# The expert stage of a small ViT tower on one core: each array half sums its own blocks, and whole layers of neighbouring tiles alternate

## The chip, the cores and the metric

The kernel runs on one core of a Trainium2 chip. The metric is the device time of one execution in microseconds; less is better. The kernel before takes 239.02 us (median of 3 runs, 238.78 to 239.74).

## The reference, cut to what matters

Four images are cut into 196 patches each (784 tokens of 192 numbers). After a quantised patch embedding and one attention block, a router picks two of 16 experts for every token, and each expert is a two-layer network with an exact gelu between the layers:

```python
h = _L0_tok_ref(x, L0_tok_w, L0_tok_b)                      # 4 x 196 x 192
h = h + _L0_attn_ref(_layernorm(h), ...)                    # 12 heads of 16
x = _layernorm(h)
logits = jnp.einsum('bld,ed->ble', x, Wr)                   # 16 experts
top_p, top_idx = jax.lax.top_k(softmax(logits), 2)
def step(y, params):
    W1e, b1e, W2e, b2e, ge = params                         # 192x768, 768, 768x192, 192
    hid = jax.nn.gelu(jnp.einsum('bld,df->blf', x, W1e) + b1e, approximate=False)
    out = jnp.einsum('blf,fd->bld', hid, W2e) + b2e
    return y + ge[..., None] * out
h = h + x + y
```

## The kernel before, in words

The embedding, the attention and the router take about the first 125 us and are not touched. The router gives each token two slots, one in each of its experts' tiles. A **tile** is 128 slots of one expert; there are 16 of them (e = 0 to 15, `LAST` is 15), and one **extra tile** with these inputs, for an expert that has more than 128 tokens. Token rows are scattered into the table `slots` in DRAM by GpSimd (L508, and L539 for the extra tile's rows: two scatters for each of the first 8 tiles, queued on GpSimd behind the tile's own result scatter, L530) and come back as `xs`. The first three tiles do not wait for that way: TensorE gathers them in PSUM from one-hot matrices (`gather_early`, `gather_image`, L1139 and L1147), which VectorE makes in `mark_slots` (L817). From tile 3 on `turn_tokens` (L1299) turns a tile with four small transposes. VectorE copies the turned tile into `xsT` (L921, L924).

The numbers of a token are 192, three thirds of 64. TensorE's array is used as two halves of 64 rows that work at the same time. The upper half holds thirds 0 and 1 of the tokens in `xsT[0:64]`, the lower half thirds 1 and 2 in `xsT[64:128]`. The first layer has six hidden blocks of 128 units, in three pairs. In a pair each half sums two thirds of its own block (`first_thirds`, `hidden_thirds`, L1309). The third that is missing lies on the other half, so the halves cross over: the upper one adds its third to the lower one's block and the other way round (`hidden_last_third`, L1318 and L1319). Before that TensorE waits on its own semaphore `halves_done`, until both blocks have their two thirds. The blocks take PSUM banks 0 to 3, two pairs at a time, so a pair also waits until ScalarE's gelu (L682) has read the pair two before it (`gelu_done`).

The second layer (`second_two`, L1324) has 12 matmuls of 192 columns into two banks, one for each array half, and its first waits for `eo_ready` of the tile before: VectorE must have added the bias and the two halves (L982, L983). Then VectorE weights the rows (L1034) and GpSimd scatters them to `halves_out` (L530). In the program's order TensorE puts the second layer of tile e - 1 in thirds between the pairs of the first layer of tile e. The weights of 8 tiles lie in a ring; SyncE issues the load of tile e + 8 when tile e has `eo_ready` (L369, L373, L374).

```python
first_thirds(e, 0)
first_thirds(e, 1)
first_last_third(e, 0)
if pipelined:
    second_two(e - 1, 0)
first_last_third(e, 1)
```

VectorE works in program order: `bring_tokens(e + 2)`, then the sums of tile e; after tile 0's tokens it also counts the tiles (`count_tiles`, L934 to L945) and, before the sums of tile 0, finds the extra tile's rows (`find_extra`, L954 to L970). At the end the extra tile's result is scattered (L550), both halves of `halves_out` are loaded (L349), added to the residual and stored. Each f32 matmul of the program stands in the trace as two instructions, called passes here.

## Time and profile before

| | |
|---|---|
| median of 3 runs | 239.02 us |
| the profiled execution's own time | 241.56 us |
| its span, first to last instruction | 239.7 us |
| TensorE busy | 192.1 us, 80% of the span |
| VectorE, ScalarE, GpSimd busy | 46%, 35%, 27% |
| second-layer matmuls, L1324 | 40.0 us in 384 passes |
| first-layer matmuls, L1309, L1318 and L1319 | 34.0, 21.4 and 21.4 us |
| gelu, L682 | 96 times, 364 ns each |

The profile is one execution; its rows give the start of an instruction from the span's start, its time, its engine and line, and behind it in brackets how long the engine had been idle and what ended that. Ends of matmuls are modelled, so a busy share of TensorE says little; starts, and the waits of others for a matmul, say more. "PE" is TensorE, "PEld" its weight loads, DVE is VectorE, ACT ScalarE, POOL GpSimd, SP SyncE.

### The profile page before, as it was taken

What the parts mean: (1) busy time and instruction counts of PE and PEld (TensorE: products, weight loads), DVE (VectorE), ACT (ScalarE), POOL (GpSimd) and SP (SyncE); (2) the same over time, 40 slices, a digit from 0 to 9 for tenths busy, and PEclk for the clock granted to TensorE, in tenths of its full rate; (3) what the DMA queues carried; (4) which work ended last, traced back from release to release, by engine and by line L of the source; (5) the groups of instructions that cost most, each with busy time, mean ns of one, the idle gap of its engine ahead of it and who ended that gap; (6) DMA issues with size and microseconds to landing.
All of it is one profiled execution on the core that took longest, in us unless ns stands there. A gap on an engine that the chain in (4) does not pass through costs nothing. (4 is left out here: it accounts for less than half of the span.)

```text
span 239.7 us, 5042 instructions
## 1 busy us (share of the span) xinstructions
PE 192.1 (80%) x1916; PEld 154.8 (65%) x1916; DVE 111.3 (46%) x362; ACT 83.1 (35%) x225; POOL 65.6 (27%) x82
## 2 busy tenths in 40 slices
PE   0199699799999888779889687887877799979840
PEld 0167567475776655447669586666767799969740
DVE  0598305845677873534654352222222253541174
ACT  2242443365545443443041222323333344422200
POOL 8803100000001016160263304444444442130300
PEclk9999799999999999796876999999999999997996
DMA  6992565658977997652010376687776753000073
GB/s 180 306 234 67 124 155 125 136 143 232 244 178 233 369 363 252 194 161 79 3 52 15 82 221 222 216 253 238 218 245 224 238 178 110 16 21 19 33 204 102
DMA packets 27271, 40.04 MB, mean 167 GB/s; under 512 B 8251, under 2 KB 21294, under 8 KB 27246
## 3 DMA queue, kind: packets, MB, share of 16 engines
q1 hardware_dynamic: 19790, 32.85, 46.6%
q10 hardware_dynamic: 5152, 4.05, 6.9%
q0 software_dynamic: 2304, 2.80, 3.6%
q8 instruction: 16, 0.26, 0.4%
q14 instruction: 9, 0.07, 0.1%
HBM read 30.50 MB, written 10.40 MB: 171 GB/s over the span
## 5 line engine op out<-in xcount | busy, mean ns | idle before, releaser
L682 ACT ACTIVATE hT<-ps,ring 128x128 f32<-128x128 f32 x96 | 29.8, 364 | 65.1 <-PE ps L1319 51.5
L1324 PE MATMUL ps<-ring,hT 64*128 64x192 f32 x384 | 40.0, 327 | 1.8 <-issue 1.8
L1309 PE MATMUL ps<-room,ring 64*128 64x128 f32 x408 | 34.0, 294 | 7.3 <-ACT hT L682 5.7
L859 DVE TENSOR_REDUCE mx<-ps 98x2 f32<-98x392 f32 x48 | 25.9, 563 | 21.6 <-PE ps L1201 21.4
L1309 PEld LDWEIGHTS ps<-room,ring 64*128 64x128 f32 x408 | 28.8, 198 | 9.7 <-ACT hT L682 7.0
L1324 PEld LDWEIGHTS ps<-ring,hT 64*128 64x128 f32 x384 | 31.3, 189 | 2.5 <-issue 2.5
L530 POOL DMA_INDIRECT halves_out<-room x15 | 15.0, 998 | 52.7 <-DVE room L1034 52.7
L1318 PE MATMUL ps<-room,ring 64*128 64x128 f32 x102 | 21.4, 297 | 6.2 <-remote 4.7
L486 POOL TENSOR_TENSOR rstd<-var,power 98x2 f32<-98x2 f32 x8 | 5.6, 702 | 71.1 <-DVE var L755 71.1
L982 DVE TENSOR_TENSOR room<-ps,ringb 128x192 f32<-128x192 f32 x16 | 5.7, 357 | 40.0 <-PE ps L1324 36.4
L1318 PEld LDWEIGHTS ps<-room,ring 64*128 64x128 f32 x102 | 17.3, 200 | 9.1 <-remote 5.9
L1319 PE MATMUL ps<-room,ring 64*128 64x128 f32 x102 | 21.4, 297 | 0.0
L508 POOL DMA_INDIRECT slots<-rows,slotu x16 | 15.7, 983 | 13.2 <-DVE rows L801 4.4
L1201 PE MATMUL ps<-room 128*98 128x196 bf16 x96 | 16.1, 258 | 1.7 <-DVE mx L859 1.3
L1319 PEld LDWEIGHTS ps<-room,ring 64*128 64x128 f32 x102 | 17.2, 200 | 0.0
L1126 PE MATMUL ps<-room 128*98 128x196 bf16 x96 | 16.6, 256 | 0.3 <-ACT x_sb L634 0.3
L539 POOL DMA_INDIRECT slots<-rows,room x16 | 15.4, 964 | 5.1 <-issue 5.1
L1221 PE MATMUL ps<-mxp,pick_room 128*98 128x392 bf16 x48 | 16.5, 343 | 0.0
L1201 PEld LDWEIGHTS ps<-room 128*98 128x98 bf16 x96 | 9.4, 123 | 9.6 <-DVE mx L859 6.5
L634 ACT ACTIVATE prob_more<-ps 98x392 f32<-98x392 f32 x24 | 11.9, 498 | 10.7 <-PE ps L1221 10.2
L634 ACT ACTIVATE x_sb<-ps 98x392 f32<-98x392 f32 x24 | 11.8, 497 | 10.6 <-PE ps L1221 10.4
L603 ACT CAST parts<-ps 128x392 bf16<-128x392 f32 (+1 forms) x24 | 9.2, 406 | 11.6 <-PE ps L1171 6.6
(179 smaller groups left out, 309.5 us busy)
## 6 DMA issues: line engine op xcount, KB each, us to landing
ring<-w SPq DMA_DIRECT2D x17, 579.0 KB
ring<-w SPq DMA_DIRECT2D x17, 576.0 KB
room<-parts_out SPq DMA_DIRECT2D x48, 73.5 KB, 2.9
parts_out<-parts SPq DMA_DIRECT2D x12, 147.0 KB, 4.0
ringb<-b SPq DMA_DIRECT2D x17, 96.0 KB
slots<-padrow ACTq DMA_DIRECT2D x4, 388.0 KB, 11.1
halves_out<-padrow SPq DMA_DIRECT2D x1, 1176.0 KB
slots<-padrow ACTq DMA_DIRECT2D x1, 1164.0 KB, 13.4
```

The costliest lines, as they stand in the source:

```text
L508: nc.gpsimd.indirect_dma_start(slots, bass.IndirectOffsetOnAxis(slotu[:, b, k, i:i + 1], axis=0), rows[k][:, 2 * b + i, :], None, bounds_c ...
L539: nc.gpsimd.indirect_dma_start(slots, bass.IndirectOffsetOnAxis(extra_slot[:, k, e:e + 1], axis=0), rows[k][:, e, :], None, bounds_check=( ...
L634: nc.scalar.activation(prob(n), ps[0:TP, 2 + n % 2, 0:2 * NQ].rearrange("p (k n) -> p k n", k=2), ACT.Exp, scale=HD ** -0.5).then_inc(exp_ ...
L682: nc.scalar.activation(hT[:, e % 2, m, :], ps[:, hidden_bank(PAIRS * e + m // 2, m % 2), 0:CAP], ACT.Gelu, bias=ring2[:, e % RING, FC * D ...
L859: V.tensor_reduce(mx[:, i // 6, 2 * (i % 6):2 * (i % 6) + 2], ps[0:TP, n % 2, 0:2 * NQ].rearrange("p (h n) -> p h n", h=2), AX, ALU.max).t ...
L1126: mm(ps[0:TP, 2 + n % 2, NQ * kt:NQ * (kt + 1)], kst[:, b % 3, s, TP * kt:TP * (kt + 1)], qst[:, b % 3, s, :], start=(kt == 0), stop=False ...
L1201: last = mm(ps[0:TP, n % 2, NQ * j:NQ * (j + 1)], qst[:, b % 3, hd, TP * qt:TP * (qt + 1)], kst[:, b % 3, hd, :], start=True, stop=True)
L1221: last = mm(ps[0:TP, 2 + n % 2, 0:2 * NQ].rearrange("p (k n) -> p k n", k=2), pick[:, s, :], mxp[:, b % 2, :].unsqueeze(1).to_broadcast([P ...
L1309: last = mm(blocks[i], ring1[rows, r, at:at + P], tokens[rows, k, :], start=(third == 0), stop=False)
L1318: mm(blocks[1], ring1[0:HALF, r, at:at + P], tokens[0:HALF, 0, :], start=False, stop=True).then_inc(done, 1)
L1319: mm(blocks[0], ring1[HALF:P, r, at:at + P], tokens[HALF:P, 1, :], start=False, stop=True).then_inc(done, 1)
L1324: last = mm(out_half, hidden[rows, m, :], ring2[rows, r, D * m:D * (m + 1)], start=(m == 0), stop=(m == FC - 1))
```

## The change

The host writes the first layer's weights in another order, so that all three thirds of a block lie on one half. The lower half's copy of third 0 and the upper half's copy of third 2 come from two more VectorE copies for each tile, of 64 partitions by 128, which cross from one half to the other (`spread`). The crossing matmuls, the waits on `halves_done` and its semaphore are gone; the number of matmuls stays (18 and 12 for a tile). All six blocks of a tile now lie in one pair of banks, three blocks beside each other in each, and tiles alternate between banks 0, 1 and 2, 3. The gelus of a tile start when its whole first layer is done. TensorE does whole layers: first(e), turn(e + 1), second(e - 1). `mark_slots` of the last image is done one tile earlier, and the extra tile's tokens are copied before the sums of tile 13; they were copied before those of tile 14. The last tile's first layer now stands ahead of the extra tile's second.

```diff
-        xsT = view(6 * CAP).rearrange("p (b k n) -> p b k n", b=3, k=2)
+        xsT = view(9 * CAP).rearrange("p (b k n) -> p b k n", b=3, k=3)
...
-        def hidden_bank(pair, odd):
-
-            return 2 * (pair % 2) + odd
+        def hidden_block(e, m):
+
+            return ps[:, 2 * (e % 2) + m % 2, CAP * (m // 2):CAP * (m // 2 + 1)]
...
+                if e >= 2:
+                    act.wait_ge(w2_done, 2 * (e - 1))
+                act.wait_ge(w1_done, 2 * (e + 1))
                 for m in range(FC):
-                    act.wait_ge(w1_done, FC * e + 2 * (m // 2) + 2)
-                    if m == 0 and e >= 2:
-                        act.wait_ge(w2_done, 2 * (e - 1))
...
+            def spread(slot, turned, done):
...
+                V.tensor_copy(to[:, 0:2], turned).then_inc(done, 1)
+                V.tensor_copy(to[0:HALF, 2], turned[HALF:P, 1]).then_inc(done, 1)
+                V.tensor_copy(to[HALF:P, 2], turned[0:HALF, 0]).then_inc(done, 1)
...
+            mark_slots(IMG - 1, 1)
             bring_tokens(0)
             place(IMG - 1)
             weigh(IMG - 1)
-            for e in range(1, GATHERED):
-                mark_slots(IMG - 1, e)
+            mark_slots(IMG - 1, 2)
             bring_tokens(1)
             count_tiles()
...
-                else:
+                if e + 3 == NE:
                     with dve.If(n > 0):
                         bring_extra(0)
...
+            def first(r, tokens, block, done):
+
+                for pair in range(PAIRS):
+                    for k in range(3):
+                        for odd, rows in enumerate(upper_lower):
+                            at = P * (3 * pair + k)
+                            last = mm(block(2 * pair + odd), ring1[rows, r, at:at + P], tokens[rows, k, :],
+                                      start=(k == 0), stop=(k == 2))
+                            if pair == PAIRS - 1 and k == 2:
+                                last.then_inc(done, 1)
...
+            gather_image(EARLY, 1)
+            first_layer(0)
+            gather_image(IMG - 1, 1)
+            gather_early(2)
+            gather_image(EARLY, 2)
+            gather_image(IMG - 1, 2)
+            count()
+            first_layer(1)
+            second_layer(0)
+            for e in range(2, LAST):
                 if e == RING:
                     n = extra_tiles(pe)
-                if e == LAST:
+                first_layer(e)
+                turn_tokens(e + 1)
+                if e == LAST - 1:
                     with pe.If(n > 0):
+                        pe.wait_ge(gelu_done, FC * e)
+                        turn_extra(0)
+                second_layer(e - 1)
+            with pe.If(n > 0):
+                pe.wait_ge(xsT_ready, 3 * NE)
+                extra_first(0)
+            second_layer(LAST - 1)
+            first_layer(LAST)
+            with pe.If(n > 0):
+                extra_second(0)
+                pe.wait_ge(gelu_done, FC * NE)
+            later_tiles(pe, n, later_tile)
+            second_layer(LAST)
...
-    upper = np.stack([thirds[0, 0], thirds[1, 0], thirds[0, 1]], axis=3)
-    lower = np.stack([thirds[2, 1], thirds[1, 1], thirds[2, 0]], axis=3)
+    upper = np.stack([thirds[0, 0], thirds[1, 0], thirds[2, 0]], axis=3)
+    lower = np.stack([thirds[1, 1], thirds[2, 1], thirds[0, 1]], axis=3)
```

How the instructions stand on TensorE in the middle of the stage, at the start of tile 8's turn, before: L1309 are the own thirds, L1318 and L1319 the crossing ones, L1299 the transposes, L1324 the second layer of tile 7.

```order
L1309 MATMUL ps<-room,ring 128x128 [waits gelu_done,xsT_ready,ring_in0]
L1309 MATMUL ps<-room,ring 128x128 x3
L1309 MATMUL ps<-room,ring 128x128 [waits gelu_done]
L1309 MATMUL ps<-room,ring 128x128 x3
L1318 MATMUL ps<-room,ring 128x128 [waits halves_done]
L1319 MATMUL ps<-room,ring 128x128
L1324 MATMUL ps<-ring,hT 128x192 [waits gelu_done,eo_ready,counts_read]
L1324 MATMUL ps<-ring,hT 128x192
L1324 MATMUL ps<-ring,hT 128x192 [waits gelu_done]
L1324 MATMUL ps<-ring,hT 128x192
L1318 MATMUL ps<-room,ring 128x128 [waits halves_done]
L1319 MATMUL ps<-room,ring 128x128
```

And with the change, where the first layer is L1323, the transposes L1306 and the second layer L1331:

```order
L1323 MATMUL ps<-room,ring 128x128 [waits gelu_done,xsT_ready,ring_in0]
L1323 MATMUL ps<-room,ring 128x128 x17
L1306 MATMUL ps<-con,room 128x64 [waits xsT_ready,xs_in1]
L1306 MATMUL ps<-con,room 128x64 x3
L1331 MATMUL ps<-ring2,hT 128x192 [waits gelu_done,eo_ready]
L1331 MATMUL ps<-ring2,hT 128x192
L1331 MATMUL ps<-ring2,hT 128x192 [waits gelu_done]
L1331 MATMUL ps<-ring2,hT 128x192
```

The wait for `eo_ready` now has the whole first layer and the transposes ahead of it, and the next tile's `xsT_ready` has the second layer ahead of it.

TensorE at the start of the stage, before, from the gathering of tile 1 (L1147) to that of tile 2 (L1139 and the second L1147); L1309 to L1319 between them are first layers of tiles 0 and 1, L1290 the count of the slots, L1324 a third of tile 0's second layer.

```order
L1147 MATMUL ps<-prob_more,rows 128x128 x8
L1290 MATMUL ps<-acc,onesb 98x16
L1309 MATMUL ps<-room,ring 128x128 x4
L1318 MATMUL ps<-room,ring 128x128
L1319 MATMUL ps<-room,ring 128x128
L1309 MATMUL ps<-room,ring 128x128 x8
L1318 MATMUL ps<-room,ring 128x128
L1319 MATMUL ps<-room,ring 128x128
L1324 MATMUL ps<-ring,hT 128x192 x4
L1318 MATMUL ps<-room,ring 128x128
L1319 MATMUL ps<-room,ring 128x128
L1139 MATMUL ps<-con,room 128x128 x2
```

And with the change, where gathering is L1147 and L1155 and the count L1298:

```order
L1147 MATMUL ps<-con,room 128x128 x2
L1155 MATMUL ps<-prob_more,rows 128x128 x4
L1323 MATMUL ps<-room,ring 128x128 x18
L1155 MATMUL ps<-prob_more,rows 128x128 x4
L1147 MATMUL ps<-con,room 128x128 x2
L1155 MATMUL ps<-prob_more,rows 128x128 x8
L1298 MATMUL ps<-acc,onesb 98x16
L1323 MATMUL ps<-room,ring 128x128 x18
L1331 MATMUL ps<-ring,hT 128x192 x12
```

Tile 2's gathering and the count now stand ahead of tile 1's first layer.

VectorE near the end, before: the last copy of tokens (L924), the sums of tile 13 (L982 to L1034), the extra tile's copy (L974), and the sums of tile 14.

```order
L924 COPY room<-ps 128x256 [waits w1_done,t_done]
L982 TENSOR_TENSOR room<-ps,ringb 128x192 [waits ring_in5,w2_done]
L983 TENSOR_TENSOR room<-room,ps 128x192 [waits dve_link]
L1034 TENSOR_SCALAR room<-room 128x192 [waits added1,xs_in2,eo_ready]
L1025 COMPARE_AND_BRANCH
L974 COPY room<-ps 128x256 [waits extra_turned]
L1025 UNCONDITIONAL_BRANCH
L982 TENSOR_TENSOR room<-ps,ringb 128x192 [waits ring_in6,w2_done]
```

And with the change (L921 to L923 are the three copies, L990 to L1042 the sums):

```order
L921 COPY room<-ps 128x256 [waits w1_done,t_done]
L922 COPY room<-ps 64x128
L923 COPY room<-ps 64x128
L1033 COMPARE_AND_BRANCH
L921 COPY room<-ps 128x256 [waits extra_turned]
L922 COPY room<-ps 64x128
L923 COPY room<-ps 64x128
L1033 UNCONDITIONAL_BRANCH
L990 TENSOR_TENSOR room<-ps,ringb 128x192 [waits ring_in5,w2_done]
L991 TENSOR_TENSOR room<-room,ps 128x192 [waits dve_link]
L1042 TENSOR_SCALAR room<-room 128x192 [waits added1,xs_in2,eo_ready]
```

One copy is now three, and the extra tile's stand ahead of the sums of tile 13.

## Rows read from the trace of the kernel before

**Rows 1.** Chain that ended last: start us, us, what.

```profile
201.94 0.12 PE ps L1299 x4
202.56 0.66 PE ps L1324 x8
204.09 0.89 PE ps L1309 x16
```

**Rows 2.** Stretches: us, busy of PE, PEld, DVE, ACT, POOL; clock; DMA share; GB/s.

```profile
150.90:186.10 35.20, 27.77 (x376) 24.88 (x378) 8.73 (x25) 11.19 (x36) 17.43 (x18) 1.00 0.73 236
196.60:209.30 12.70, 12.70 (x198) 12.70 (x198) 5.92 (x16) 5.62 (x18) 3.12 (x3) 1.00 0.27 96
213.00:218.70 5.70, 4.05 (x42) 4.06 (x42) 1.36 (x4) 1.32 (x5) 0.97 (x1) 0.70 0.05 17
```

**Rows 3.** Timeline of SyncE, the first and the last of 8 weight loads.

```profile
144.68 0.34 SPq L369 DMA_DIRECT2D ring<-w  x1
...
186.08 0.33 SPq L369 DMA_DIRECT2D ring<-w  x1
```

**Rows 4.** Groups of instructions by line, 150.9 to 186.1 us.

```profile
L1309 PE MATMUL ps<-room,ring 64*128 64x128 f32 x140 | 11.6, 287 | 3.5 <-ACT hT L682 3.5
L539 POOL DMA_INDIRECT slots<-rows,room x12 | 11.6, 963 | 3.7 <-issue 3.7
...
L682 ACT ACTIVATE hT<-ps,ring 128x128 f32<-128x128 f32 x36 | 11.2, 363 | 25.3 <-PE ps L1319 17.4 <-remote 5.7 <-issue 2.2
...
L1318 PE MATMUL ps<-room,ring 64*128 64x128 f32 x34 | 7.1, 289 | 3.9 <-remote 3.4 <-PE ps L1309 0.2
```

**Rows 5.** Timeline of one tile beside the scatters L539, about 188 us.

```profile
187.51 0.28 PE L1299 MATMUL ps<-con,room 64*128 64x64 f32 x4
...
188.15 0.82 PE L1324 MATMUL ps<-ring,hT 64*128 64x192 f32 x8
188.78 0.42 DVE L924 COPY room<-ps 128x256 f32<-128x256 f32 x1 [2.38 <-PE ps L1299]
...
190.24 0.37 PE L1318 MATMUL ps<-room,ring 64*128 64x128 f32 x1 [1.27 <-remote]
```

**Rows 6.** Timeline of one later tile, without L539.

```profile
199.95 0.36 DVE L982 TENSOR_TENSOR room<-ps,ringb 128x192 f32<-128x192 f32 x1 [1.60 <-PE ps L1324]
...
201.74 0.32 PE L1299 MATMUL ps<-con,room 64*128 64x64 f32 x4
...
202.10 0.42 DVE L924 COPY room<-ps 128x256 f32<-128x256 f32 x1 [0.58 <-PE ps L1299]
...
204.13 0.36 DVE L982 TENSOR_TENSOR room<-ps,ringb 128x192 f32<-128x192 f32 x1 [1.61 <-PE ps L1324]
```

**Rows 7.** Timeline of the stage's start, 132 to 145 us.

```profile
132.50 0.25 DVE L934 TENSOR_TENSOR room<-ps,con 98x96 f32<-98x96 f32 x1
...
133.51 0.37 PE L1318 MATMUL ps<-room,ring 64*128 64x128 f32 x1 [0.74 <-PE ps L1309]
...
134.19 0.17 DVE L945 SCALAR_TENSOR_TENSOR room<-room,con 98x16 f32<-98x16 f32 x1
...
135.61 0.72 PE L1309 MATMUL ps<-room,ring 64*128 64x128 f32 x8 [1.16 <-ACT hT L682]
...
139.94 0.42 DVE L921 COPY room<-ps 128x256 f32<-128x256 f32 x1 [5.58 <-PE ps L1147]
...
144.76 0.92 PE L1324 MATMUL ps<-ring,hT 64*128 64x192 f32 x8 [1.62 <-issue]
```

**Rows 8.** Timeline of the end, around the extra tile, 212 to 223 us.

```profile
212.10 0.93 PE L1324 MATMUL ps<-ring,hT 64*128 64x192 f32 x8
...
214.11 0.42 DVE L974 COPY room<-ps 128x256 f32<-128x256 f32 x1
...
214.67 1.58 PE L1309 MATMUL ps<-room,ring 64*128 64x128 f32 x16 [1.65 <-DVE room L974]
...
220.38 2.11 PE L1324 MATMUL ps<-ring,parts 64*128 64x192 f32 x24
```

More of the change, by code:

```diff
@@ L1290, in count, with turn @@
                 mm(ps[0:TP, COUNTS_BANK, 0:NE], onesb[:, :], acc[:, IMG, :], start=True, stop=True).then_inc(counted, 1)
+            upper_lower = slice(0, HALF), slice(HALF, P)
+            def turn(e, bank, done):
+                for k in range(2):
+                    for half, rows in enumerate(upper_lower):
+                        last = tr(ps[:, bank + half, HALF * k:HALF * (k + 1)], xs[rows, e, HALF * k:HALF * k + P],
+                                  ident[rows, rows])
+                        if k:
+                            last.then_inc(done, 1)
@@ L1292, in turn_tokens @@
             def turn_tokens(e):
                 pe.wait_ge(xs_in[load_of(e)], 16)
-                if e:
-                    pe.wait_ge(xsT_ready, e)
-                for k in range(2):
-                    for half, rows in enumerate((slice(0, HALF), slice(HALF, P))):
-                        last = tr(ps[:, 6 + half, HALF * k:HALF * (k + 1)], xs[rows, e, HALF * k:HALF * k + P],
-                                  ident[rows, rows])
-                        if k:
-                            last.then_inc(t_done, 1)
@@ L1304, in hidden_thirds @@
-            def hidden_thirds(r, pair, blocks, tokens, halves):
-                for third in range(2):
-                    at = P * (3 * pair + third)
-                    for i, rows, k in ((0, slice(0, HALF), third), (1, slice(HALF, P), 1 - third)):
-                        last = mm(blocks[i], ring1[rows, r, at:at + P], tokens[rows, k, :],
-                                  start=(third == 0), stop=False)
-                        if third:
-                            last.then_inc(halves, 1)
@@ L1314, in hidden_last_third @@
-            def hidden_last_third(r, pair, blocks, tokens, halves, count, done):
-                at = P * (3 * pair + 2)
-                pe.wait_ge(halves, 2 * count)
-                mm(blocks[1], ring1[0:HALF, r, at:at + P], tokens[0:HALF, 0, :], start=False, stop=True).then_inc(done, 1)
-                mm(blocks[0], ring1[HALF:P, r, at:at + P], tokens[HALF:P, 1, :], start=False, stop=True).then_inc(done, 1)
+                pe.wait_ge(xsT_ready, 3 * e)
+                turn(e, 6, t_done)
@@ new lines, in first @@
+            def first(r, tokens, block, done):
[6 more added lines that the diff above has]
+                            if pair == PAIRS - 1 and k == 2:
+                                last.then_inc(done, 1)
@@ L1355, in later_tile, with first_layer, second_layer @@
                 extra_second(i)
-            def first_thirds(e, j):
-                pair = PAIRS * e + j
-                if pair >= 2:
-                    pe.wait_ge(gelu_done, 2 * (pair - 1))
-                hidden_thirds(e % RING, j, [ps[:, hidden_bank(pair, odd), 0:CAP] for odd in range(2)],
-                              xsT[:, e % 2, :, :], halves_done)
-            def first_last_third(e, j):
-                pair = PAIRS * e + j
-                hidden_last_third(e % RING, j, [ps[:, hidden_bank(pair, odd), 0:CAP] for odd in range(2)],
-                                  xsT[:, e % 2, :, :], halves_done, pair + 1, w1_done)
-            def second_two(e, j):
-                for m in (2 * j, 2 * j + 1):
-                    if m == 0:
-                        pe.wait_ge(counts_read, 1)
-                    if m == 0 and e:
-                        pe.wait_ge(eo_ready, e)
+            def first_layer(e):
+                pe.wait_ge(ring_in[e % RING], 48 * (e // RING + 1))
+                pe.wait_ge(xsT_ready, 3 * (e + 1))
+                if e >= 2:
+                    pe.wait_ge(gelu_done, FC * (e - 1))
+                first(e % RING, xsT[:, e % 2, :, :], lambda m: hidden_block(e, m), w1_done)
+            def second_layer(e):
+                if e == 0:
+                    pe.wait_ge(counts_read, 1)
+                else:
+                    pe.wait_ge(eo_ready, e)
+                for m in range(FC):
                     pe.wait_ge(gelu_done, FC * e + m + 1)
```

87 lines of the change are left out of this document (22 added, 65 removed).

## The prediction

> **What bounds the kernel now.** I read the page first, then the stretches of the expert stage, then the chain, and last two single tiles. TensorE is the bound wherever the stage runs undisturbed. From 196.6 to 209.3 us it is busy 12.70 of 12.70 us [rows 2], and the sums of neighbouring tiles (L982) start at 199.95 and 204.13, so a tile takes 4.18 us [rows 6]. The chain prices its parts: 16 passes of the first layer 0.89 us, 8 of the second 0.66 us, the four transposes 0.12 us [rows 1]. A tile has 36 passes of the first (2.0 us) and 24 of the second (1.97 us); with the transposes that is 4.1 us, and nothing is left to gain there.
>
> The first half of the stage runs otherwise. The first and the last of eight weight loads lie at 144.68 and 186.08 us [rows 3], seven periods of 5.91 us, though the tile's work is the same. DMA has a share of 0.73 there [rows 2], and the loads run eight tiles ahead, so I don't take them for the limit. TensorE is idle for 35.20 - 27.77 = 7.4 us of about six tiles [rows 2], and all of it stands at two places: the pair that waits for the gelu of the pair two before (L1309, 3.5 us) and the crossing matmuls that wait for `halves_done` (L1318, 3.9 us) [rows 4]. What else is new in this half are the scatters L539, twelve of 963 ns in these six tiles [rows 4].
>
> Two tiles side by side show what they do. Beside L539 the transposes end at 187.51 + 0.28 = 187.79, and the copy that waits for nothing but them starts at 188.78, 0.99 us late [rows 5]. Without L539 the same step goes from 201.74 + 0.32 = 202.06 to 202.10 [rows 6]. In between TensorE keeps its pace: the 8 second-layer passes take 0.82 us [rows 5]. The crossing matmul at 190.24 has waited 1.27 us for TensorE's own signals, though nothing else is in its way [rows 5]. So I read it thus: **the array is not held, its completion signals arrive late**, by 1 us and sometimes nearly 2, and what makes a tile slow is the number of short waits on fresh signals. Before, a tile has six increments of `halves_done`, six of `w1_done`, two of the transposes and two of the second layer, 16, and five or six places where TensorE waits at once for something that hangs on one of them.
>
> **The change, part by part.** *Signals.* The six of `halves_done` are gone and `w1_done` falls to two, so 16 become 6, and no matmul waits on TensorE's own signals. What remains are three waits a tile, each with a layer of other work in front. The gelus of tile e - 1 (six of 363 ns, 2.2 us [rows 4]) have a whole first layer and a second before the banks are wanted again, 4 us. The sums `eo_ready` (L982 and L983, 0.36 us for the first [rows 6], so 0.7 us) have the next first layer and transposes ahead, 2.1 us, so they stand a lateness of 1.2 us. The copies of the next tokens have only the second layer, 1.97 us, ahead of the first layer that reads them. That is the tightest.
>
> *Copies.* Three replace one. The whole one takes 0.42 us [rows 6]. No row has 64 partitions by 128 across the halves. The nearest rows are 0.25 us for 96 columns out of PSUM (L934 [rows 7]) and 0.36 us for 192 (L982 [rows 6]); between them 128 columns come to 0.29 us, which I take. The bounds are 0.25 and 0.42 for each. The chain of copies is then 0.42 + 2 x 0.29 = 1.0 us, and VectorE, busy for 8.73 of 35.20 us in the slow half [rows 2], has the 0.6 us free.
>
> *The slow tiles.* Eight of them fall from 5.91 to 4.1 us plus the wait w for the tokens. With a signal 0.99 us late, copies 1.0 us and 0.1 us to be seen, less the 1.97 us of the second layer: w = 0.1 us. With one nearly 1.9 us late (1.27 us of waiting and some work before it) w = 1.1 us. There are fewer signals now that could queue, which speaks for the lower end; against that, the second layer's signals and so `eo_ready` can be late too. I take w = 0.45 us, a little under the middle, so 4.55 us a tile: 8 x (5.91 - 4.55) = **10.9 us** gained. With w = 0 it is 14.5, with w = 1.1 it is 5.7.
>
> *The quiet tiles.* Five, from 4.18 to 4.1 us: **0.4 us**.
>
> *The start.* Up to the tokens of tile 2 (copy at 139.94 [rows 7]) TensorE no longer does 24 passes of tile 1's first layer (1.33 us), 8 of tile 0's second (0.66 us), nor the waits of 0.74 and 1.16 us [rows 7]: 3.9 us, so the gathering of tile 2 ends near 136.0. VectorE then has `count_tiles` ahead of the copy (132.50 to 134.36 in [rows 7], 1.86 us; it lay in VectorE's idle time and now doesn't), 0.1 us for the count, and the old way from the copy to tile 1's second layer, 144.76 - 139.94 = 4.82 us [rows 7], with 0.6 us of copies more. That makes 143.5 us, 1.2 earlier than 144.76. There TensorE has also done 16 passes of tile 2's first layer and a turn that stood behind before, 1.0 us. Together **2.1 us** (0 if the signals of the gathering are late by 2 us, 3 if the gathering ends at 135). The earlier `mark_slots` costs nothing as long as VectorE waits for the gathering, as it does for 5.58 us at 139.94 [rows 7]; without that cover it is its own 0.9 us.
>
> *The end.* Before, the second layer of tile 13 ends at 212.10 + 0.93 = 213.03, TensorE waits 1.65 us for the extra tile's copy, and the extra tile's second layer ends at 220.38 + 2.11 = 222.49 [rows 8], 9.46 us later. The clock is granted at 0.70 on average there [rows 2], so part of the stretch runs at the lower level, 1.2 GHz, after that idle time. With the change the copy is issued beside the second layer of tile 13. The two tiles' copies, 2.0 us and 0.3 us of signal, against 1.97 us: 0.4 us of waiting. Then come first, second, the first layer of tile 15, **which now stands ahead**, and the extra second: 2.0 + 1.97 + 2.0 + 1.97 = 7.9 us, 8.3 in all and about 8.5 with two transposes in f32 and one branch. Gain **0.9 us**; without the step of tile 15 it would be 2.9. What follows 222.49 (scatter, load, sums, store, 17.2 us) is untouched.
>
> The sum is 2.1 + 10.9 + 0.4 + 0.9 = 14.3 us. From the profiled execution's span of 239.7 us this is 225.4; that execution's own time is 2.5 us over the median of the runs, and I apply the same difference to the median: 239.0 - 14.3 = **224.7 us**.
>
> In the Trainium skill, "TensorE: Matmul & The Clock Gate", section "The cost: per-tile semaphore tail", increments of matmuls are said to serialize, at 26.3 ns each. By that the ten increments fewer would be worth about 0.26 us a tile as an estimate, and signals could never be 0.99 us late, so the slow tiles would have to be the array's own. The late copy and the steady pace of the matmuls [rows 5] speak against it; it is the first rival below.
>
> **The rivals.** *The array or its supply is truly held by the scatters.* Two L539 of 0.96 us [rows 4] would hold 1.7 us in each tile, which is just the distance of 5.91 to 4.18. Then the eight tiles gain only the 0.08 us that the quiet ones do, 0.6 us, and the sum is 2.1 + 0.6 + 0.4 + 0.9 = 4.0 us: 235.0. For it speaks that the sizes match; against it that TensorE's idle time carries the names of two waits and that passes in a row are not longer beside L539.
>
> *The token signal is late by nearly 2 us in every tile.* Then w = 1.1 us, the gain is 2.1 + 5.7 + 0.4 + 0.9 = 9.1 us: 229.9. For it: the crossing wait of 1.27 us. Against: the late copy itself was late by 0.99 us [rows 5], and it had more signals about it.
>
> *Slower: the copies become the bound.* A tile can't be shorter than the first layer and turn, then signal and three copies in a row: 2.0 + 0.12 + 0.28 + 0.42 + 2c + 0.1 = 2.92 + 2c. Before, eight tiles of 5.91 and four of 4.18 us take 64.0 us, 5.33 on average; start and end give 3.0/12 = 0.25 more. It decides from c = 1.33 us on. With copies across the halves of 1.6 us each a tile takes 6.1 us and the time is 12 x 6.12 - 64.0 - 3.0 = 6.4 us longer: 245.4. Against it: no VectorE operation of up to 256 columns in these rows takes more than 0.42 us.
>
> *No effect*, if late `eo_ready` takes the place of the late halves: it needs w = 1.75 us in each of the eight tiles, while `eo_ready` alone has 1.2 us of room.
>
> **How the numbers follow.** My forecast (w from 0 to 0.9) has a chance of 0.72 and spans 220.5 to 228.5 with the bounds of start and copies; the late token in every tile 0.12; the held array 0.09; no effect 0.03; slower 0.04. The range goes to 231.5, so that it takes in the late token, and leaves out the held array and what lies behind it. A measurement of this kernel can tell 0.5%, 1.2 us; faster than that come the first three cases, 0.93.
>
> **What would show it.** In the profile after, the sums of neighbouring tiles should lie about 4.5 us apart while L539 runs and 4.1 after; the first layer's first matmul should be the one that is idle, put down to the third copy, by under 1 us; the second layer should hardly wait for `eo_ready`. The copies should take near 0.29 us, tile 1's second layer should start near 143.5, and no stretch at the end should be below full clock. If the stage's first half keeps 5.9 us with matmuls that run on without named waits, the reading of late signals is wrong. If the copies start on time and still end late, the price of the copies is.

## The result, and the profile after

The changed kernel takes 237.02 us (median of 23 runs), the kernel before 239.68 in as many runs beside it: a ratio of 0.9903, 95% interval 0.9875 to 0.9931, so 1.7 to 3.0 us faster. 224.7 was predicted, with a range of 220.0 to 231.5. The sign is right, the size is a fifth of it, and the time lies outside the range. Executions of one kernel fall into a faster and a slower state, a few per cent apart; the ratios compare the faster ones, while the profile of before and three of those below (the changed kernel with small loads, with all rows in bounds, and the six-and-four order) are of slower ones.

The profiled execution has a span of 235.2 us against 239.7. That of before took 1.9 us more than its own median, so not all of the 4.5 us between them are the change's. They still show by their places where the forecast gain is missing:

| stretch | before | after | gained | forecast |
|---|---|---|---|---|
| to the first sums of the stage (L982, now L990) | 143.91 | 142.65 | 1.3 | 1.2 |
| from there to the sums of tile 8, beside the extra scatters | 47.54 | 47.12 | 0.4 | 11.9, with 1.0 of work done ahead |
| from there to the end of tile 13's second layer | 21.58 | 20.35 | 1.2 | 0.4 |
| from there to the end of the extra tile's | 9.46 | 8.58 | 0.9 | 0.9 |
| the rest | 17.2 | 16.5 | 0.7 | 0 |

In the third row 0.85 us are no gain: tile 8's sums were late, and the next ones came 3.29 us behind them instead of 4.14.

Weight loads of the changed kernel, the first and the last of eight, answer to [rows 3]:

```profile
143.41 0.34 SPq L370 DMA_DIRECT2D ring<-w  x1
...
184.78 0.33 SPq L370 DMA_DIRECT2D ring<-w  x1
```

Seven periods in 41.37 us are 5.91 us each, to the hundredth what they were. The first period is short, since TensorE has done work ahead; the seven from the sums of tile 1 to those of tile 8 take **6.28 us on average, where they took 5.91 before and 4.55 was forecast**. They differ widely (8.46, 6.16, 5.69, 4.14, 7.59, 6.12 and 5.76 us), where before all lay between 5.68 and 6.15. The stretches (busy time of PE, PEld, DVE, ACT, POOL, then the granted clock, the DMA share and GB/s), beside [rows 2]:

```profile
145.00:190.00 45.00, 39.79 (x483) 36.24 (x481) 14.50 (x43) 11.59 (x42) 22.78 (x24) 0.89 0.72 243
197.20:209.80 12.60, 12.60 (x193) 12.33 (x189) 8.98 (x27) 4.96 (x18) 3.12 (x3) 1.00 0.16 54
```

In the second TensorE never stops, as before. In the first it now looks busier than before (39.79 of 45.00), though it does the same tiles no faster, and the clock is below full, which it was not. One tile of the timeline, that of 8.46 us, shows what these averages hide:

```profile
147.51 0.29 PE L1306 MATMUL ps<-con,room 64*128 64x64 f32 x4
...
147.63 3.67 PE L1331 MATMUL ps<-ring,hT 64*128 64x192 f32 x23
148.56 0.98 POOL L531 DMA_INDIRECT halves_out<-room  x1 [0.30 <-issue]
...
149.84 0.98 POOL L540 DMA_INDIRECT slots<-rows,room  x1 [0.30 <-issue]
...
151.12 0.96 POOL L540 DMA_INDIRECT slots<-rows,room  x1 [0.30 <-issue]
...
151.69 0.42 PE L1331 MATMUL ps<-ring,hT 64*128 64x192 f32 x1 [0.39 <-issue]
...
153.20 1.66 ACT L683 ACTIVATE hT<-ps,ring 128x128 f32<-128x128 f32 x6 [9.60 <-remote]
153.20 0.42 DVE L921 COPY room<-ps 128x256 f32<-128x256 f32 x1 [6.13 <-remote]
...
154.37 3.91 PE L1323 MATMUL ps<-room,ring 64*128 64x128 f32 x36 [2.26 <-issue]
```

The second layer's 24 passes, 2.2 us elsewhere, spread over 147.63 to 152.11, and nothing in the profile is named that they wait for. The transposes are over at 147.80, and the copy that waits for them starts at 153.20: 5.4 us late, not 1 to 2. After a gap of 2.26 us the first layer runs at the lower level of the clock, 1.2 GHz, and takes 3.91 us instead of 2.2. The transposes are not alone: the gelus (L683), which wait for the first layer, start at the same 153.20. The trace also holds the time of each signal. Those of the first layer, over at 147.68, came at 151.69 and 153.09, those of the transposes at 153.15 and 153.18, those of the second layer, over at 152.11, at 153.39 and 153.43: one behind the other, in the order of the work. Of the seven tiles two are like this one (the other is that of 7.59 us, with signals up to 4.95 us late); in the other five no signal is more than 1.7 us late.

Where no extra scatter runs, the tile is as forecast: sums 4.14 us apart (4.1 forecast, 4.18 in [rows 6]) and copies of 0.29 and 0.28 us (0.29 forecast).

```profile
197.19 0.36 DVE L990 TENSOR_TENSOR room<-ps,ringb 128x192 f32<-128x192 f32 x1 [0.94 <-PE ps L1331]
...
200.35 0.29 DVE L922 COPY room<-ps 64x128 f32<-64x128 f32 x1
200.67 0.28 DVE L923 COPY room<-ps 64x128 f32<-64x128 f32 x1
201.33 0.36 DVE L990 TENSOR_TENSOR room<-ps,ringb 128x192 f32<-128x192 f32 x1 [0.37 <-PE ps L1331]
```

So are, in this trace, the start ([rows 7]: tile 1's second layer at 143.44, forecast 143.5) and the length of the end ([rows 8]: the extra tile's second layer ends at 216.55 + 2.15 = 218.70, at full clock, 8.58 us behind that of tile 13; 8.5 was forecast):

```profile
143.44 2.23 PE L1331 MATMUL ps<-ring,hT 64*128 64x192 f32 x24 [1.50 <-DVE room L991]
...
216.55 2.15 PE L1331 MATMUL ps<-ring,parts 64*128 64x192 f32 x24
```

The 9.46 us with which the end is compared, however, belong to that one execution of the kernel before. In three other traces of it, taken below without the extra scatters, with small loads and with the scatters placed, TensorE is idle for the same 1.65 us, the clock stays full behind it, and the stretch takes 7.95 us. Without the scatters it goes from 197.11 + 0.92 = 198.03 to 203.86 + 2.12 = 205.98 (L1316 is the second layer there, L1301 the first):

```profile
197.11 0.92 PE L1316 MATMUL ps<-ring,hT 64*128 64x192 f32 x8
...
199.68 1.16 PE L1301 MATMUL ps<-room,ring 64*128 64x128 f32 x16 [1.65 <-DVE room L966]
...
203.86 2.12 PE L1316 MATMUL ps<-ring,parts 64*128 64x192 f32 x24
```

Against these the change makes the end 0.6 us longer; the 0.9 us of the table come of the half clock of [rows 2], which took 9.46 - 7.95 = 1.5 us.

### The profile page after: what moved, and what is told of

It reads as the page before. It is cut to its first block, busy times and chain, and to the rows that moved or that the text cites. A ratio compares the mean times of both kernels' runs of the same rounds, so it can differ in the third digit from the quotient of the medians.

```text
span 235.2 us, 5077 instructions
## 1 busy us (share of the span) xinstructions
PE 193.2 (82%) x1916; PEld 157.4 (67%) x1916; DVE 121.3 (52%) x396; ACT 79.7 (34%) x225; POOL 65.5 (28%) x82
## 4 chain that ended last, share of the span: by engine, by line
PE 66%; DVE 15%; issue 8%; DMA 6%; ACT 3%; POOL 1%; SPq 0%; DVEq 0%; ACTq 0%; POOLq 0%
PE ps L1323 14%; PE ps L1331 14%; PE ps L1179 4%; PE ps L1123 4%; DVE mx L860 3%; PE ps L1209 3%; PE ps L1155 3%; PE ps L1229 3%; DMA wt_sb<-wtok 3%; PE ps L1134 3%; PE ps L1079 2%; PE ps L1193 2%; PE ps L1083 2%; PE ps L1273 2%; DMA h<-halves_out 2%
## 5 line engine op out<-in xcount | busy, mean ns | idle before, releaser
L683 ACT ACTIVATE hT<-ps,ring 128x128 f32<-128x128 f32 x96 | 26.5, 374 | 61.4 <-PE ps L1323 44.2
L1323 PE MATMUL ps<-room,ring 64*128 64x128 f32 x612 | 43.2, 294 | 3.1 <-issue 2.3
L1323 PEld LDWEIGHTS ps<-room,ring 64*128 64x128 f32 x612 | 41.2, 207 | 4.5 <-issue 4.3
L1331 PE MATMUL ps<-ring,hT 64*128 64x192 f32 x384 | 39.4, 336 | 4.7 <-issue 2.3
L1331 PEld LDWEIGHTS ps<-ring,hT 64*128 64x128 f32 x384 | 32.7, 190 | 7.9 <-issue 6.3
L531 POOL DMA_INDIRECT halves_out<-room x15 | 15.0, 998 | 46.0 <-DVE room L1042 45.7
L921 DVE COPY room<-ps 128x256 f32<-128x256 f32 x17 | 7.2, 422 | 28.4 <-PE ps L1306 11.1
L1209 PEld LDWEIGHTS ps<-room 128*98 128x98 bf16 x96 | 9.5, 123 | 9.5 <-DVE mx L860 6.5
L635 ACT ACTIVATE prob_more<-ps 98x392 f32<-98x392 f32 x24 | 11.9, 498 | 10.9 <-PE ps L1229 10.4
L990 DVE TENSOR_TENSOR room<-ps,ringb 128x192 f32<-128x192 f32 x16 | 5.7, 357 | 17.9 <-PE ps L1331 13.3
L1079 PE MATMUL ps<-con 128*128 128x512 bf16 x44 | 12.5, 398 | 0.0
L1134 PEld LDWEIGHTS ps<-room 128*98 128x98 bf16 x96 | 10.4, 128 | 2.5 <-issue 0.9
L1179 PE MATMUL ps<-xnT,wqkv_sb 128*128 128x196 f32 x48 | 10.4, 374 | 1.3 <-ACT xnT L617 1.2
```

Source lines behind the costliest of these rows:

```text
L635: nc.scalar.activation(prob(n), ps[0:TP, 2 + n % 2, 0:2 * NQ].rearrange("p (k n) -> p k n", k=2), ACT.Exp, scale=HD ** -0.5).then_inc(exp_ ...
L683: nc.scalar.activation(hT[:, e % 2, m, :], hidden_block(e, m), ACT.Gelu, bias=ring2[:, e % RING, FC * D + m:FC * D + m + 1]).then_inc(gelu ...
L1079: mm(ps[:, bank, :], con[:, 0:64].bitcast(BF16), con[:, 0:256].bitcast(BF16), start=True, stop=True)
L1134: mm(ps[0:TP, 2 + n % 2, NQ * kt:NQ * (kt + 1)], kst[:, b % 3, s, TP * kt:TP * (kt + 1)], qst[:, b % 3, s, :], start=(kt == 0), stop=False ...
L1179: last = mm(ps[:, bank_of(kind, b, i), NQ * n:NQ * (n + 1)], wqkv_sb[:, k, P * tile:P * (tile + 1)], xnT[:, k, :], start=(n == 0 and k == ...
L1209: last = mm(ps[0:TP, n % 2, NQ * j:NQ * (j + 1)], qst[:, b % 3, hd, TP * qt:TP * (qt + 1)], kst[:, b % 3, hd, :], start=True, stop=True)
```

## The experiments

Sixteen runs, in the order they were made. Beside each time stands the **tile**: the mean of the seven periods from the sums of tile 1 to those of tile 8. Chips differ by a few us, so later runs have a ratio to the kernel before on their own chip.

**Scatters or streaming weights?** Both fill this half of the stage, so both kernels ran without either. Without the scatters the loop body on GpSimd is cut:

```diff
-                if e < NT:
-                    with pool.If(n > 0):
-                        for k in range(2):
-                            nc.gpsimd.indirect_dma_start(
-                                slots, bass.IndirectOffsetOnAxis(extra_slot[:, k, e:e + 1], axis=0),
...
-                sp.wait_ge(extra_scattered, 16 * 2 * NT)
+                sp.wait_ge(pad_in, 16 * (EOG + 1))
```

With small loads:

```diff
-                load_first(e)
-                load_second(e)
...
+                sp.dma_start(ring1[:, r, 0:HALF], w1[e][:, 0:HALF]).then_inc(ring_in[r], 16)
+                sp.dma_start(ring2[:, r, 0:HALF], w2[e][:, 0:HALF]).then_inc(ring_in[r], 16)
...
```

> The changed kernel without the two scatters of extra rows that GpSimd issues for each of the first eight tiles (left out: the extra tile's rows stay padding); the weight loads stay. If those scatters make TensorE slow or its signals late: the sums of tiles 1 to 8 lie 4.2 us apart where they lay 6.3, no half clock in the stage, about 237 - 7 x 2.1 = 222 us. If the streaming weights alone do it: 6 us a tile as before, 235 to 237 us. If it takes both at once: as in the first case.

> The changed kernel with all scatters, but the weight loads of tiles 8 to 15 cut to 64 columns of each layer (left out: the rest of those tiles' weights, which stay those of eight tiles before). If the streaming weights make TensorE slow, alone or together with the scatters: 4.2 us a tile and about 222 us. If the scatters alone do it: 6 us a tile, 235 to 237 us.

> The kernel before without the same two scatters a tile (left out: the extra tile's rows). If the cause is the same in both kernels and the scatters are needed for it: 4.2 us a tile instead of 5.9, about 239.5 - 7 x 1.7 = 227.5 us. If the streaming weights do it alone: no change. If the many signals of the kernel before are late by themselves: in between.

> The kernel before with the weight loads of tiles 8 to 15 cut to 64 columns of each layer (left out: the rest of those weights). If the streaming weights are needed for the slow tiles: 4.2 us a tile and about 227.5 us. If the scatters alone make signals late, as the prediction has it: 5.9 us a tile, 239 us.

| | time, us | tile, us |
|---|---|---|
| before (times on this chip, tile of the first profile) | 237.8 to 242.9 | 5.91 |
| before without scatters | 224.9 | 4.18 |
| before with small loads | 239.9 | 5.90 |
| changed without scatters | 222.2 | 4.14 |
| changed with small loads | 238.0 | 6.47 |

The stretches of the kernel before, without scatters, and with small loads:

```profile
144.00:178.00 34.00, 34.00 (x518) 33.77 (x518) 11.96 (x33) 14.62 (x47) 7.79 (x9) 1.00 0.94 310
```

```profile
151.00:186.00 35.00, 27.69 (x376) 24.61 (x372) 8.63 (x24) 11.11 (x36) 17.50 (x18) 1.00 0.22 47
```

With DMA at a share of 0.94 TensorE is busy without a gap; with it at 0.22 it is idle for 7.3 us, as in [rows 2]. The scatters alone are the cause. From the first sums to those of tile 8 the changed kernel takes 47.12 us with them and 32.06 without, the kernel before 47.54 and 33.69: 15.1 and 13.9 us. And **without them the change is worth 224.9 - 222.2 = 2.7 us** (two runs of each), as it is with them. The prediction had put the right suspect on record and the wrong way in which it acts.

**Which property of the scatters?** Most rows of an extra scatter are not extra, and have an index out of bounds. Here every row has a place:

```diff
...
-                link(V.tensor_copy(extra_slot, extra_slotf))
+                link(V.scalar_tensor_tensor(extra_slot, tokid[:, :, :], float((NE + NOV) * CAP), extra_slotf,
+                                            ALU.add, ALU.min))
```

> The changed kernel, all 16 scatters of extra rows kept, but a row that is not extra gets an index of its own behind the table (1568 rows more) in place of one out of bounds, so that every one of the 98 rows of a scatter is written. If it is the index out of bounds that makes TensorE slow: 4.2 us a tile, 222 to 224 us. If any third scatter in a tile does: no change, 235 to 238 us. If the rows that are really written do it: slower than 238.

237.42 us, ratio 0.981 (0.973 to 0.989), tile 6.48. The queue of GpSimd's transfers between 145 and 190 us did carry the rows, 1.75 MB against 0.73 MB in the changed kernel (the second line; packets, MB, share of the time of the DMA engines):

```profile
q0 software_dynamic: 1008, 1.75, 10.3%
```

```profile
q0 software_dynamic: 1016, 0.73, 5.0%
```

Neither the indices nor the bytes make a difference that shows. Next, half of them, and apart from that, in the changed kernel without the extra scatters, a step of the end: the last tile's first layer back behind the extra tile's second.

```diff
-                        for k in range(2):
+                        for k in range(1):
```

```diff
             second_layer(LAST - 1)
-            first_layer(LAST)
             with pe.If(n > 0):
                 extra_second(0)
+            first_layer(LAST)
```

> The changed kernel with one scatter of extra rows for a tile instead of two (left out: the extra rows of the tokens' second experts). If each scatter holds TensorE for a fixed time (15 us over 16, 0.93 each): half of it goes, 229.5 us. If only two in a row queue up and do harm: near 222. If one does as much as two: 236.

> The changed kernel without the extra scatters (left out: the extra tile's rows), and the first layer of tile 15 behind the second layer of the extra tile instead of ahead of it. If the path to the end goes through the extra tile's second layer, as the prediction has it: 2.0 us less than the 222.2 us of the same kernel without this step, 220.2. If the last tile's own layers and sums set the end: no gain, or up to 1 us lost.

Half the scatters: 229.99 us, tile 4.97, most tiles 4.6. That is nearly the 4.55 us that had been forecast for twice as many. By the times, on two chips, the price is 7.8 us for eight, 0.98 each; by the traces, from the first sums to those of tile 8, 37.86 - 32.06 = 5.8 us, 0.72 each, where sixteen cost 15.1, 0.94 each. The later last layer gained nothing: 223.3 us (three of four runs 222.4 to 224.0) against 222.2, and its profile shows the path change over to the last tile, whose second layer (L1323 there) now waits for its own gelus:

```profile
206.92 2.23 PE L1323 MATMUL ps<-ring,hT 64*128 64x192 f32 x24 [2.49 <-ACT hT L675]
```

**Signals or TensorE itself?** The number of signals was changed both ways, and one scatter a tile was moved.

```diff
-                            if pair == PAIRS - 1 and k == 2:
+                            if pair == PAIRS - 1 and k == 2 and odd:
                                 last.then_inc(done, 1)
```

(and so for the transposes and the second layer); then

```diff
                             if pair == PAIRS - 1 and k == 2:
                                 last.then_inc(done, 1)
+                            elif k == 2:
+                                last.then_inc(spare, 1)
```

(and so for the second layer's steps); then, with half the scatters,

```diff
                     with pool.If(n > 0):
+                        pool.wait_ge(t_done, 2 * e + 8)
```

> The changed kernel with all 16 extra scatters, but one increment where there were two (only the lower half's last matmul counts), so 3 signals of TensorE a tile instead of 6. If beside a scatter every signal waits its turn of 0.7 us and that is the price: some 2 us less for each of 8 tiles, about 222 to 226 us. If a scatter holds TensorE for a fixed time whatever it signals: 235 to 238 us.

> The changed kernel with all 16 extra scatters, and an increment of a semaphore that nobody waits for on the last matmul of every block and every step of the second layer: 14 more signals, 20 a tile. If signals have a price beside a scatter: over 245 us. If the scatter alone sets it: 235 to 238 us.

> The changed kernel with one extra scatter a tile (left out: the extra rows of the second experts), as in the run of half the scatters, 230 us, but GpSimd waits with it until the transposes of the tile that is then turned have signalled, so that it runs beside the copies and is over before the second layer signals. If a scatter delays the signals that fall into it, and nothing else: 4.2 us a tile, 223 to 224 us. If it holds TensorE itself: 230 us as before.

Three signals a tile: 237.2 us, tile 6.27 (ratio 0.984, two runs, 0.952 to 1.016). Twenty: 238.6 us, tile 6.26, ratio 0.993 (0.989 to 0.997), which can't be told from the changed kernel's. The number has no price that shows. (The Trainium skill, "TensorE: Matmul & The Clock Gate", "The cost: per-tile semaphore tail", gives 26.3 ns for each; 14 more would be 0.37 us a tile as an estimate, and no run here shows that much: the tiles of that run without extra scatters take 4.13 us, as with six signals.) The place has one: the same eight scatters cost 7.8 us where they fell and 225.3 - 222.2 = 3.1 us, tile 4.35, behind the transposes' signal (ratios on their own chips 0.957 and 0.935, the latter 0.914 to 0.956 from two runs). By the traces the placed eight cost still less: 33.55 - 32.06 = 1.5 us from the first sums to those of tile 8, 0.19 each, against 5.8 where they fell; the first sums themselves lie 2.7 us later in that run (145.09 against 142.39), and no extra scatter precedes them. Two tiles side by side, first where it fell:

```profile
167.29 0.98 POOL L531 DMA_INDIRECT halves_out<-room  x1 [2.32 <-DVE room L1042]
...
168.06 0.31 PE L1306 MATMUL ps<-con,room 64*128 64x64 f32 x4
...
168.18 2.20 PE L1331 MATMUL ps<-ring,hT 64*128 64x192 f32 x24
168.57 0.97 POOL L540 DMA_INDIRECT slots<-rows,room  x1 [0.31 <-issue]
...
170.06 0.42 DVE L921 COPY room<-ps 128x256 f32<-128x256 f32 x1 [3.05 <-remote]
...
171.22 1.01 PE L1323 MATMUL ps<-room,ring 64*128 64x128 f32 x13 [0.84 <-issue]
```

and then placed:

```profile
167.16 0.32 PE L1307 MATMUL ps<-con,room 64*128 64x64 f32 x4
167.16 0.97 POOL L531 DMA_INDIRECT halves_out<-room  x1 [1.94 <-DVE room L1043]
...
167.28 2.20 PE L1332 MATMUL ps<-ring,hT 64*128 64x192 f32 x24
...
167.51 0.42 DVE L922 COPY room<-ps 128x256 f32<-128x256 f32 x1 [0.63 <-PE ps L1307]
...
168.44 0.97 POOL L541 DMA_INDIRECT slots<-rows,room  x1 [0.30 <-issue]
...
169.28 1.98 PE L1324 MATMUL ps<-room,ring 64*128 64x128 f32 x32
170.12 0.36 DVE L991 TENSOR_TENSOR room<-ps,ringb 128x192 f32<-128x192 f32 x1 [1.55 <-PE ps L1332]
```

In the first the copy comes 170.06 - 168.37 = 1.7 us after the transposes' end, in the second 0.03 us. The 24 passes of the second layer take 2.20 us in both (L1332 in the second, where lines are one further down; the rows of the first layer, x13 and x32, are cut off by the end of the window). In the second the sums are late instead (the second layer gives way to the next first layer at 169.28, the sums start at 170.12), but they have two us to spare. It is a signal due **around and behind the end** of a scatter's span that is late; one within L531's span, at 167.48, was not. The times of the signals in all the traces kept bear this out: of those due 0.9 to 1.1 us after the start of a scatter that follows no other within 0.6 us, 56 of 65 came more than 0.25 us late; of those due 0.1 to 0.3 us after it none of 63, of those due 1.4 to 3 us after it none of 264. The Trainium skill says why the span may end early ("Perfetto Trace Analysis", "DMA Instruction — SWDGE (GPSIMD)"): the profiler's end is that of the generating of descriptors, not of the transfer. The trace of the changed kernel agrees: the tile's own scatters land a median of 5.7 us after their issue. Which of the two delays a signal, no run here shows; nor was a scatter ever replaced by other work of GpSimd of the same length.

**Place or density?** All sixteen scatters with places: first another order of time (`at` counts them, two for a tile up to tile 2, then one),

```diff
+            with pool.If(n > 0):
+                extra_rows(range(2))
             for e in range(LAST):
...
+                at = [2 + 2 * min(i, 3) + max(i - 3, 0) for i in (e, e + 1)]
...
+                    with pool.If(n > 0):
+                        pool.wait_ge(t_done, 2 * e + 8)
+                        extra_rows(range(at[0], min(at[1], 2 * NT)))
```

then, in both kernels, only the wait ahead of the two:

```diff
                     with pool.If(n > 0):
+                        pool.wait_ge(t_done, 2 * e + 8)
                         for k in range(2):
```

> The changed kernel with the same 16 extra scatters in another order of time: two ahead of tile 0's result, two each for tiles 0 to 2 and one each for tiles 3 to 10, all behind the transposes' signal. If place and density set the price (0.13 us for a placed single one, some 1 us for the second of two): 222.2 + 8 x 0.13 + 6 x 1.0 = 227 to 229 us, faster than both kernels. If each of the 16 costs 0.93 us wherever it stands: 237.

> The changed kernel with its two extra scatters a tile for tiles 0 to 7, both behind the transposes' signal. The second one runs into the end of the second layer. If only the signals that fall into a scatter are late: 4.2 us plus 0.5 to 1 us a tile, 227 to 231 us, and no half clock. If three scatters in a tile are too many wherever they stand: 235 to 238 us.

> The kernel before with the same wait ahead of its two extra scatters. Its TensorE signals all through a tile, so no place is free of signals: if a scatter delays the signals that fall into it, little or nothing is gained, 234 to 240 us. If it is the placing alone: as far down as the changed kernel goes, 230.

Spread, which fell between its two expectations: ratio 0.965 (0.960 to 0.969); six scatters in the 7.3 us from 144.51 make a tile of 9.0 and one of 6.4 us, tiles with a single one mostly take 4.1 to 4.4, and the last comes too late for the extra tile. Two in a row placed: 0.962 (0.957 to 0.967), tile 5.41, at full clock all through the stage. The kernel before with the same wait: 1.005 (1.000 to 1.011), tile 5.88, no gain; its tiles now take 4.3 to 5.1 and 7.4 to 8.1 us by turns, with a stretch of half clock at 163 us. That its signals leave no gap as wide is a reading and not shown. In the run with two in a row the third scatter, L531, is pushed over the next transposes, and TensorE's second layer comes apart with no wait named (13 and 11 passes; the window starts within the 13):

```profile
164.60 0.98 POOL L531 DMA_INDIRECT halves_out<-room  x1 [0.30 <-issue]
164.63 1.45 PE L1332 MATMUL ps<-ring,hT 64*128 64x192 f32 x12
...
166.34 1.26 PE L1332 MATMUL ps<-ring,hT 64*128 64x192 f32 x11 [0.26 <-issue]
```

Then each of the two got a place of its own, the second behind the second layer's signal (`w2_done`), for tiles 1 to 8; and two orders with fewer full tiles, in which the extra tile's weights are loaded ahead of the wait for the scatters:

```diff
-                if e < NT:
+                if 1 <= e <= NT:
...
                         for k in range(2):
+                            pool.wait_ge(w2_done if k else t_done, 2 * e + (4 if k else 8))
...
```

```diff
-                if e < NT:
+                if 1 <= e <= 2 * NT - 5:
...
+                        for k in range(2 if e <= 5 else 1):
+                            i = 2 * (e - 1) + k if e <= 5 else 5 + e - 1
+                            pool.wait_ge(w2_done if k else t_done, 2 * e + (4 if k else 8))
...
+                sp.wait_ge(extra_scattered, 16 * 2 * NT)
                 sp.dma_start(xs[:, 0, :], slots[bass.ds(i * CAP + NE * CAP, CAP), :]).then_inc(extra_in, 16)
```

> The changed kernel with all 16 extra scatters, two a tile for tiles 1 to 8, the first behind the transposes' signal, the second behind the signal of the second layer that follows, so that neither covers a signal. If the place alone sets the price: 4.2 to 4.5 us a tile, 223 to 226 us on the chip of the first runs, a ratio to the kernel before of 0.93 to 0.945. If three scatters in a tile are too many wherever they stand: 5.3 us a tile as with both in a row, a ratio of 0.96.

> The changed kernel with all 16 extra scatters, two a tile for tiles 1 to 5 and one a tile for tiles 6 to 11, each behind a signal of TensorE as in the run before; the extra tile's weights are loaded ahead of the wait for the scatters. If only tiles with three scatters pay: 5 x 1.1 + 6 x 0.2 = 6.7 us over the kernel without them, about 2 us less than in the run before, a ratio to the kernel before of 0.95 to 0.96. If the extra tile's rows now come too late: 0.97 and a wait of TensorE before the extra tile.

> As the run before, but two extra scatters a tile for tiles 1 to 6 and one for tiles 7 to 10, so that the last one is issued a tile earlier. If the late rows were the only loss left: one more tile of 5.2 us, and the wait of 2.4 us and the half clock behind it (some 4 us together) gone, a ratio to the kernel before of 0.94 to 0.95. If the rows still come too late: 0.956 as before.

| | ratio, interval | most tiles with three scatters, us | with two, us |
|---|---|---|---|
| each placed, 229.1 us | 0.964 (0.952 to 0.976) | 5.1 to 5.3 | |
| five and six tiles, 233.1 us | 0.956 (0.948 to 0.964) | 5.2 to 5.3 | 4.2 to 4.3 |
| six and four tiles, 230.4 us | 0.955 (0.945 to 0.964) | 5.2 to 5.3 | 4.2 to 4.3 |

(Here the tile's own L531 counts as one. The three times are of three chips; the ratios compare.) The second expectation of the first of these came true: three scatters are 3 x (0.97 + 0.30) = 3.8 us in a tile of 4.14, and one meets a signal all the same: in its trace the second layer that is over at 162.34, between L531 and the next scatter, is answered by its sums at 164.31. The five-and-six order lost time to a wait for the extra tile's rows,

```profile
201.99 0.43 PE L1341 MATMUL ps<-con,room 128*128 128x128 f32 x2 [2.36 <-DMA room<-slots]
```

which the six-and-four order doesn't have, for one more full tile; the ratios of the two can't be told apart, so the gain expected from that order did not show. All three are **faster than both kernels**: about 4% less than the kernel before, where the change alone gives 1%.

## Why the prediction was wrong, step by step

- *TensorE bounds the quiet tiles, 4.1 us:* right, 4.14; the gain per tile was 0.04 us, not 0.08.
- *Copies 0.29 us, 1.0 us in a row, hidden beside the second layer:* right. The rival in which they bound the tile needed 1.33 us each.
- *The start, 2.1 us:* right to 0.1 us where it can be read (143.44), in part by luck: in the other traces of the changed kernel and its variants the first sums lie anywhere from 141.2 to 148.5 us (142.65 here).
- *The end, 0.9 us:* its new length is right (8.58 against 8.5), the gain is not. It was taken from 9.46 us that hold the half clock of one execution; against the 7.95 us of three other traces of the kernel before the change loses 0.6 us. That the table shows the forecast 0.9 is luck. That the last tile's first layer, standing ahead, costs 2.0 us at the end is wrong: moved back it gained nothing, since the last tile's own path then ends last.
- *Weights streaming at a DMA share of 0.73 are not the limit:* right, shown by the small loads.
- *"The array is not held, its completion signals arrive late", so that w = 0.45 us:* **this step failed.** w is 6.28 - 4.14 = 2.1 us on average, and the upper bound of 1.1 didn't hold it. The prediction's own sign against it came: the first half kept its length with matmuls that run on without named waits. Half of the reading is true: with one extra scatter a tile the transposes' signal is 1.0 to 1.7 us late (2.6 in the first of these tiles), matmuls keep pace, and most tiles take 4.6 us. With two, three scatters follow each other nearly without a gap; in two tiles of seven all signals are held up to about 5 us, and TensorE's passes come apart with no wait named. The bound came from one late signal of before [rows 5], and that from a kernel in which TensorE itself stood still at its short waits and so had few passes that could have been seen to slow down. The pace of 8 passes in one row was taken for the pace of the whole half.
- *"What makes a tile slow is the number of short waits on fresh signals":* fallen. The change took ten signals and most waits out of a tile, and 14 more or 3 fewer made no difference. Before, the idle time stood under the names of `halves_done` and of the gelu [rows 4]; after, much of the same time stands under no name.
- *The rival "truly held by the scatters":* nearest with 235.0, at a chance of 0.09. It took the distance of 1.73 us for the scatters' own time, which no structure of the tile can win back, and both kernels did lose 1.7 to 2.1 us. With -0.6 us for the end its sum of 4.0 us would be 2.5, and 2.7 was measured. But as a fixed price it is also wrong, since placing took eight scatters from 5.8 to 1.5 us.
- *No half clock:* right for the end, wrong for the slow tiles. The changed kernel has two such stretches there, and the kernel before none; nor have the runs without the extra scatters, with half of them, or with each tile's placed. The first layers in them take 3.91 and 4.17 us instead of 2.2; that is 3.7 of the 15 us that the seven tiles lose, an estimate of the clock's part in it. No run separated it.
- *The sums:* two don't come out. "No effect" needs w = 1.81 + 3.4 / 8 = 2.2 us and not 1.75, and it is there that w lies. And the span of 220.5 to 228.5 does not hold the bounds of the start that it is said to: w = 0.9 with no gain at the start gives 230.4.

## What to carry to other kernels

When idle time stands under the names of certain waits, and a slow stretch and a quiet one differ by another engine's work, take the waits out only after running once without that work: one run would have told that it was worth about 14 us and the waits next to nothing. And a stretch of half clock that one execution shows is no gain to count on before another shows it. A tile that loses the same time under any structure is slowed from outside. Scatters on GpSimd beside a pipeline that turns on TensorE's signals were best here one at a time, started just behind the signal that has no slack.

## What the runs showed of the hardware

- An indirect scatter of GpSimd cost TensorE's pipeline 0.7 to 0.9 us on average where it fell, whether its rows were written or out of bounds, though it shares no data with it, and 0.2 us where a single one was placed; the tile's own scatter alone in a tile cost nothing that shows (4.14 us).
- TensorE's signals due around and behind the end of a scatter's span were late by 0.3 to 1.7 us, in a chain of scatters by over 5 us, and then its weight loads and matmuls also started 0.3 to 1.1 us apart without a named wait. How GpSimd's scatter and TensorE's signals meet in the chip stays open: neither the weight stream nor the number of signals nor the bytes of the scatters is it.
